# Expert groups of 256 rows in place of 512, with split weights fetched five groups ahead

### What does this kernel compute?

```python
logits = flat @ router_w.T                       # 8192 tokens, 8 experts
probs = jax.nn.softmax(logits, axis=-1)
topk_probs, topk_idx = jax.lax.top_k(probs, 2)   # two experts a token
topk_probs = topk_probs / (jnp.sum(topk_probs, axis=-1, keepdims=True) + 1e-09)
gates = ...                                      # the two weights, at their experts
h1 = jnp.einsum('nc,ehc->neh', flat, w1)         # 128 -> 341
h3 = jnp.einsum('nc,ehc->neh', flat, w3)
h = jax.nn.silu(h1) * h3
y = jnp.einsum('neh,ech->nec', h, w2)            # 341 -> 128
out = jnp.einsum('ne,nec->nc', gates, y)
```

### What does the change do?

A group has 256 rows, so `NG` becomes 71. Six weight buffers in place of three, eight row buffers in place of six; weights are asked for five groups ahead and rows four. The first two inner chunks of a group share one PSUM bank (256 columns each) for the gate and one for the value; one silu and one product handle both. The last chunk has a bank for its gate and value, with a silu and a product of its own. The rows' turning and the down-projection have one bank each in place of two. Some tiles of the attention stage (`wuT`, `w_raw`) move into the buffer `pf`, and `passed` and `leap` into one tile, to make room. `routed` keeps its size.

```diff
-        GS = HALF
+        GS = 2 * P
+        GJ = GS // P
         NG = (2 * NTOK + E * (GS - 1)) // GS
...
-        routed = nc.dram_tensor("routed", [NOROW + GS, ROW], F32, kind="Internal").ap()
+        routed = nc.dram_tensor("routed", [NOROW + HALF, ROW], F32, kind="Internal").ap()
...
-            NB = 3
-            NX = 6
-            xg = sb4("xg", [P, NX, 4, ROW])
+            NB = 6
+            NX = 8
+            NYG = 4
+            W_LEAD = NB - 1
+            X_LEAD = 4
+            xg = sb4("xg", [P, NX, GJ, ROW])
             wg = sb4("wg", [P, NB, WROW], F32R)
             xhi = sb4("xhi", [P, 2, GS], F32R)
             xlo = sb4("xlo", [P, 2, GS], F32R)
-            act1 = sb4("act1", [P, 2, GS])
+            act1 = sb4("act1", [P, 2, 2 * GS])
+            act2 = sb4("act2", [P, 2, GS])
             hT = sb4("hT", [P, 2, NF, GS])
-            yg = sb4("yg", [P, NB, 4, P])
-            m = {n: sem(n) for n in """x_turned x_high x_low up_ready silu_ready hid_ready down_ready down_drained""".split()}
+            yg = sb4("yg", [P, NYG, GJ, P])
+            m = {n: sem(n) for n in """x_turned x_high x_low up_ready silu_ready hid_ready last_up last_silu last_hid
+                down_ready down_drained""".split()}
             x_in = [sem(f"xg{u}_in") for u in range(NX)]
             w_in = [sem(f"wg{u}_in") for u in range(NB)]
-            y_out = [sem(f"yg{u}_out") for u in range(NB)]
+            y_out = [sem(f"yg{u}_out") for u in range(NYG)]
             low2 = 4 * HF
+            LASTN = FCH[-1][1]
+            assert NF == 3
+
+            def gate_bank(g):
+                return bank[3 * (g % 2)]
+
+            def value_bank(g):
+                return bank[3 * (g % 2) + 1]
+
+            def last_bank(g):
+                return bank[3 * (g % 2) + 2]
+
+            def turned(g):
+                return bank[6][:, 0:GS]
+
+            def down_bank(g):
+                return bank[7][:, 0:GS]
+
...
                     def rows_of(g):
                         row = sp.value_load(table[0:1, 0, g:g + 1], min_val=0, max_val=NOROW)
                         if g >= NX:
-                            sp.wait_ge(y_out[g % NB], 64 * ((g - NX) // NB + 1))
+                            sp.wait_ge(y_out[(g - NX) % NYG], 16 * GJ * ((g - NX) // NYG + 1))
                         sp.dma_start(xg[:, g % NX, :, :].rearrange("p j c -> p (j c)"),
-                                     routed[bass.ds(row, GS), :].rearrange("(p j) c -> p (j c)", j=4)).then_inc(x_in[g % NX], 16)
+                                     routed[bass.ds(row, GS), :].rearrange("(p j) c -> p (j c)", j=GJ)).then_inc(x_in[g % NX], 16)
 
                     def weights_of(g):
                         e = sp.value_load(table[0:1, 1, g:g + 1], min_val=0, max_val=E - 1)
@@ -2027,18 +2053,23 @@
                     rows_of(0)
                     weights_of(0)
                     rows_of(1)
+                    weights_of(1)
+                    for g in range(2, X_LEAD):
+                        rows_of(g)
+                    for g in range(2, W_LEAD):
+                        weights_of(g)
                     for g in range(NG):
-                        if g + 2 < NG:
-                            rows_of(g + 2)
-                        if g + 1 < NG:
-                            weights_of(g + 1)
+                        if g + X_LEAD < NG:
+                            rows_of(g + X_LEAD)
+                        if g + W_LEAD < NG:
+                            weights_of(g + W_LEAD)
...
                     def turn(g):
                         pe.wait_ge(x_in[g % NX], 16 * (g // NX + 1))
-                        if g >= 2:
-                            pe.wait_ge(m["x_low"], g - 1)
-                        for j in range(4):
-                            last = t.transpose(bank[6 + g % 2][:, j * P:(j + 1) * P], xg[:, g % NX, j, 0:P], ident[:, :])
+                        if g:
+                            pe.wait_ge(m["x_low"], g)
+                        for j in range(GJ):
+                            last = t.transpose(turned(g)[:, j * P:(j + 1) * P], xg[:, g % NX, j, 0:P], ident[:, :])
                         last.then_inc(m["x_turned"], 1)
 
-                    def up(g, f):
-                        if f == 0:
-                            pe.wait_ge(m["x_low"], g + 1)
-                            pe.wait_ge(w_in[g % NB], 16 * (g // NB + 1))
+                    def up(g, f, gate_to, value_to):
                         x_ = (xhi[:, g % 2, :], xlo[:, g % 2, :])
                         f0, n = FCH[f]
-                        u = NF * g + f
-                        if u >= 2:
-                            pe.wait_ge(m["hid_ready"], u - 1)
-                        mm3(bank[u % 2][0:n, :], [wg[:, g % NB, part * HF + f0:part * HF + f0 + n] for part in (0, 1)], x_, True, True)
-                        mm3(bank[2 + u % 2][0:n, :], [wg[:, g % NB, part * HF + f0:part * HF + f0 + n] for part in (2, 3)], x_, True, True
-                            ).then_inc(m["up_ready"], 1)
-
-                    def down(g, j0, j1):
-                        if j0 == 0:
-                            pe.wait_ge(m["hid_ready"], NF * (g + 1))
-                            if g >= 2:
-                                pe.wait_ge(m["down_drained"], g - 1)
-                        for j in range(j0, j1):
+                        mm3(gate_to, [wg[:, g % NB, part * HF + f0:part * HF + f0 + n] for part in (0, 1)], x_, True, True)
+                        return mm3(value_to, [wg[:, g % NB, part * HF + f0:part * HF + f0 + n] for part in (2, 3)], x_, True, True)
+
+                    def up_two(g):
+                        pe.wait_ge(m["x_low"], g + 1)
+                        pe.wait_ge(w_in[g % NB], 16 * (g // NB + 1))
+                        if g >= 2:
+                            pe.wait_ge(m["hid_ready"], g - 1)
+                        up(g, 0, gate_bank(g)[:, 0:GS], value_bank(g)[:, 0:GS])
+                        up(g, 1, gate_bank(g)[:, GS:2 * GS], value_bank(g)[:, GS:2 * GS]).then_inc(m["up_ready"], 1)
+
+                    def up_last(g):
+                        if g >= 2:
+                            pe.wait_ge(m["last_hid"], g - 1)
+                        up(g, 2, last_bank(g)[0:LASTN, 0:GS], last_bank(g)[0:LASTN, GS:2 * GS]).then_inc(m["last_up"], 1)
+
+                    def down(g):
+                        pe.wait_ge(m["hid_ready"], g + 1)
+                        pe.wait_ge(m["last_hid"], g + 1)
+                        if g:
+                            pe.wait_ge(m["down_drained"], g)
+                        for j in range(GJ):
                             for f, (f0, n) in enumerate(FCH):
-                                last = t.matmul(bank[4 + g % 2][:, j * P:(j + 1) * P], hT[0:n, g % 2, f, j * P:(j + 1) * P],
+                                last = t.matmul(down_bank(g)[:, j * P:(j + 1) * P], hT[0:n, g % 2, f, j * P:(j + 1) * P],
                                                 wg[0:n, g % NB, low2 + f * P:low2 + (f + 1) * P].bitcast(F32),
                                                 start=(f == 0), stop=(f == NF - 1))
-                        if j1 == 4:
-                            last.then_inc(m["down_ready"], 1)
+                        last.then_inc(m["down_ready"], 1)
 
                     turn(0)
                     turn(1)
                     for g in range(NG):
-                        up(g, 0)
+                        up_two(g)
                         if g:
-                            down(g - 1, 0, 2)
-                        up(g, 1)
-                        if g:
-                            down(g - 1, 2, 4)
-                        up(g, 2)
+                            down(g - 1)
+                        up_last(g)
                         if g + 2 < NG:
                             turn(g + 2)
-                    down(NG - 1, 0, 4)
+                    down(NG - 1)
...
                     def high(g):
                         act.wait_ge(m["x_turned"], g + 1)
                         if g >= 2:
-                            act.wait_ge(m["up_ready"], NF * (g - 1))
-                        a_.activation(xhi[:, g % 2, :], bank[6 + g % 2][:, :], ACT.Copy).then_inc(m["x_high"], 1)
-
-                    def silu(g, f):
-                        u = NF * g + f
-                        n = FCH[f][1]
-                        act.wait_ge(m["up_ready"], u + 1)
-                        if u >= 2:
-                            act.wait_ge(m["hid_ready"], u - 1)
-                        a_.activation(act1[0:n, u % 2, :], bank[u % 2][0:n, :], ACT.Silu).then_inc(m["silu_ready"], 1)
+                            act.wait_ge(m["last_up"], g - 1)
+                        a_.activation(xhi[:, g % 2, :], turned(g), ACT.Copy).then_inc(m["x_high"], 1)
+
+                    def silu_two(g):
+                        act.wait_ge(m["up_ready"], g + 1)
+                        if g >= 2:
+                            act.wait_ge(m["hid_ready"], g - 1)
```

(56 more changed lines are left out.)

### What does the profiler show before the change?

One profiled execution on the slowest core, in us unless ns is written; L12 is line 12 of the kernel. 1 busy time (PEld: TensorE's weight loads), 2 busy tenths in 40 slices (PEclk: granted clock), 3 DMA queues, 4 the chain that ended last, 5 costly groups with the idle time before them and its releaser, 6 DMA issues. The chain is left out here.

```text
span 2304.0 us, 39775 instructions
## 1 busy us (share of the span) xinstructions
PE 2113.4 (92%) x11828; PEld 1717.4 (75%) x11828; DVE 1663.2 (72%) x4276; ACT 1297.6 (56%) x2671; POOL 1525.8 (66%) x1446
## 2 busy tenths in 40 slices
PE   4699999999978999999999999999999994899993
PEld 2366666666756888888888888888888883788883
DVE  3789988898757777877877778778877784344444
ACT  3667676666414666666666666666666662333331
POOL 2678778877723666686785876867868767355551
PEclk9988999898968999999999999999999996999995
DMA  1960000000000001010010100100101001555545
GB/s 42 388 222 10 10 10 1 10 1 1 19 19 10 2 2 26 1 44 3 7 39 1 39 7 4 42 2 10 37 1 40 6 5 50 191 197 194 194 164 219
DMA packets 135401, 130.93 MB, mean 57 GB/s; under 512 B 82885, under 2 KB 101359, under 8 KB 135190
## 3 DMA queue, kind: packets, MB, share of 16 engines
q1 hardware_dynamic: 124950, 107.12, 15.2%
q0 software_dynamic: 9088, 17.07, 2.2%
q10 hardware_dynamic: 1152, 4.19, 0.4%
HBM read 64.78 MB, written 65.10 MB: 56 GB/s over the span
## 5 line engine op out<-in xcount | busy, mean ns | idle before, releaser
L1295 POOL TENSOR_TENSOR plo<-pf,phi 128x512 fp32r<-128x512 f32 (+1 forms) x640 | 751.9, 1186 | 339.0 <-ACT phi L1541 308.2
L1539 ACT ACTIVATE pf<-psum 128x512 f32<-128x512 f32 (+1 forms) x640 | 357.1, 558 | 411.5 <-PE psum L1372 309.3
L1541 ACT ACTIVATE phi<-psum 128x512 fp32r<-128x512 f32 (+1 forms) x640 | 355.1, 555 | 0.0
L1702 DVE CUSTOM_DVE_ANT_0 psum<-psum,ahead_wide 128x128 f32<-128x128 f32 (+3 forms) x512 | 246.8, 503 | 69.3 <-PE psum L1425 64.9
L1370 PE MATMUL psum<-phi,x_tok 128*128 128x512 f32 (+1 forms) x640 | 265.8, 415 | 2.9 <-POOL plo L1295 2.9
L2042 POOL DMA_INDIRECT chosen<-yg,xg x156 | 153.5, 984 | 152.8 <-DVE yg L2154 114.6
L1425 PE MATMUL psum<-xT,qT 128*128 128x512 f32 (+3 forms) x768 | 244.8, 347 | 4.2 <-DVE peak L1702 3.4
L1370 PE MATMUL psum<-qT,xT 128*128 128x512 f32 (+1 forms) x640 | 237.7, 371 | 2.0 <-ACT phi L1541 1.2
L1372 PE MATMUL psum<-phi,x_tok 128*128 128x512 f32 (+1 forms) x640 | 237.7, 371 | 0.0
L1371 PE MATMUL psum<-plo,x_tok 128*128 128x512 f32 (+1 forms) x640 | 237.7, 371 | 0.0
L1371 PE MATMUL psum<-qT,xT 128*128 128x512 f32 (+1 forms) x640 | 236.5, 369 | 0.0
(11 more groups left out here) (304 smaller groups left out, 5234.1 us busy)
## 6 DMA issues: line engine op xcount, KB each, us to landing
wg<-turned_w SPq DMA_DIRECT2D x39, 874.0 KB
routed<-empty SPq DMA_DIRECT2D x1, 34056.0 KB, 95.6
xg<-routed SPq DMA_DIRECT2D x39, 264.0 KB
qT<-nmax SPq DMA_DIRECT2D x512, 0.5 KB
y<-chosen SPq DMA_DIRECT2D x8, 1024.0 KB, 10.3
turned_w<-wT SPq DMA_DIRECT2D x8, 874.0 KB, 4.4
x_in_sb<-in_x SPq DMA_DIRECT2D x8, 512.0 KB, 3.4
out<-o_st ACTq DMA_DIRECT2D x8, 512.0 KB, 5.4
```

Source lines behind the costliest of these rows:

```text
L1295: g_.tensor_tensor(plo[:, T % RP, 0:n], pf[:, T % RF, 0:n], phi[:, T % RP, 0:n].bitcast(F32), ALU.subtract).then_inc(a["low_ready"], 1)
L1539: s_.activation(pf[:, T % RF, 0:n], bank[T % RS][:, 0:n], ACT.Exp)
L1541: s_.activation(phi[:, T % RP, 0:n], bank[T % RS][:, 0:n], ACT.Exp).then_inc(a["high_ready"], 1)
L1702: last = v.tensor_tensor_reduce(out=source[:, col:col + n], in0=source[:, col:col + n], in1=ahead_wide[:, HALF - n:HALF], scale=1.0, scala ...
```

### How long did it take before?

| what | before |
|---|---|
| time, median of 3 | 2306.8 us |
| the profiled execution's span | 2304.0 us |
| TensorE busy, whole span | 2113.4 us (92%) |
| matmuls of the expert stage start / end (timeline) | 1967.02 us / 2254.26 us |
| TensorE busy from 2050 to 2100 us, granted clock | 50.00 us, 1.00 |
| VectorE, ScalarE, GpSimd busy in that stretch | 23.42, 15.92, 26.79 us |
| DMA share and rate in that stretch | 0.57, 193 GB/s |
| DMA rate in slices of 0.4 us as the stage's first groups are served | up to 454 GB/s |
| one scatter on GpSimd (`chosen`), mean, 156 of them | 984 ns |
| last scatter issued / first read of `chosen` issued | 2259.64 us / 2264.92 us |

### Did it help?

The edit saved 1.1% of the run time.

The changed kernel takes 2279.76 us (median of four runs, 2276.68 to 2283.13) where the kernel before takes 2305.64 us beside it (four runs, 2304.10 to 2308.01). The ratio is 0.9887, 95% interval 0.9873 to 0.9901: 25.9 us faster, and clear of the uncertainty.

What follows compares the result with a forecast made beforehand. The matmul engine was taken to bound the expert stage: about 15 us saved there and 4 us in the tail, less 1.5 us for the table, net about 17.5 us. Predicted 2289 us, 2274 to 2306 at 8 in 10.

Steps and rivals of the forecast that it cites:

- fewer rows at an unchanged price a row: Expert stage, paced by the matmul engine: 71 groups of 256 are 18,176 rows in place of 19,968, a tenth less.
- the period of a group: Expert stage: a new group takes 3.81 us, from up-projections, 1.25 for down and 0.18 for two transposes.
- the price of the up-projections: Within a group of the expert stage: 18 matmuls at 0.122 us plus 0.18 us for switches.
- The transposes: Within a group of the expert stage: two transposes take 0.18 us.
- the stretch of the expert matmuls: Expert stage: 285.5 us for 39 groups becomes 270 us for 71, removing about 15 us.
- the shorter tail: After the expert matmuls: half a group's down and two of four scatters fewer on the path, about 4 us saved.
- The table: Before the expert stage: the table of groups is built over nearly twice the entries, costing about 1.5 us.
- the transfers do not bind: Expert stage: weights, rows and results need 3.4 us a group, 89% of 3.81, so transfers stay the rival.
- the way to a slower kernel: Expert-stage transfers: rate falls to about 270 GB/s, group 4.26 us, stage 302, kernel about 2321 us; slower given 0.11.
- five groups ahead hide the latency: Expert-stage weight requests: a lead of five groups hides latency, but not a lack of bandwidth; no size given.

### Why was the prediction right or wrong?

Forecast were 2289 us with a range of 2274 to 2306; measured were 2279.76 us, beside 2305.64 for the kernel before. The direction and the cause were right; the gain, 25.9 us, was taken for about 17.5.

**Right: fewer rows at an unchanged price a row are the gain.** The forecast said that TensorE sets the pace of the expert stage, and that rounding each expert up to 256 rows leaves 18,176 rows to compute in place of 19,968. The main cause is shown by putting the rows back alone: with 78 groups of 256, the same 19,968 rows, the kernel took 2308.0 us beside 2306.1 for the kernel before (ratio 1.0004, 0.9993 to 1.0015), where 71 groups take 2279.8. The timelines say the same: two groups of 256 take 7.36 us, one of 512 took 7.32.

**Mis-sized: the period of a group.** It was put together as 3.81 us and is 3.68 (3.69 in the mean of the stage). The term that was off is the price of the up-projections: 18 matmuls at 0.122 us and 0.09 us for each of two switches between kinds of matmul, 2.38 us. The rows of two 256-column matmuls in the attention stage give 0.12 us, with two decimals; the third digit stands in no row. In the changed kernel the two up parts take 1.49 + 0.79 = 2.28 us: the switches cost the 0.09 us that was forecast, and the matmuls behind them 0.117 us each. The transposes took 0.13 us and not 0.18. By this the stretch of the expert matmuls became 22.5 us shorter where about 15 were forecast, which is most of the distance between the gain forecast and the gain measured. In a sum that is multiplied by 71, the second decimal of a row is already 0.7 us: the distance should have been taken over ten matmuls in place of two, or as half of the 0.233 us between two 512-column matmuls of the stage itself.

The Trainium skill, in "TensorE: Matmul & The Clock Gate", section "Wait — 56ns, not 53.3ns?", gives the distance of back-to-back matmuls at the full clock as columns / 2.4 GHz plus about 2.5 ns, measured there with another number format; by that figure, an estimate for 256 columns is 109 ns. This case's float32r matmuls are a little slower, 117 ns at 256 columns, and the measurement decides.

**Mostly right: the edges of the stage.** About 4 us were expected from the shorter tail. From the last matmul to the first read of the results it is 6.7 us in place of 10.7. The table, over nearly twice the entries, was expected to cost 1.5 us, and that term was right: the chain on VectorE that builds it takes 6.5 us (1944.85 to 1951.39) in place of 5.1 (1944.51 to 1949.65). What the forecast left out is the opening behind it. From the table's last entry to the first up-matmul it is 14.8 us in place of 17.6 (14.4 to 14.9 in the seven profiles with groups of 256 rows), so the up-matmuls start 1.0 us earlier in spite of the longer table. The second group's rows, which are turned before the first up-matmul, are there 3.9 us after their request in place of 5.5, with half the bytes.

**Right, by a small margin: the transfers do not bind.** The forecast had them at 89% of the period, and named as the way to a slower kernel that smaller packets and fuller queues bring their rate down. The DMA share measured is 0.94, but with 39% of the weight bytes the period stayed 3.69 us at a share of 0.60. The rate did not fall: the queue of weights and rows, for which the forecast had worked out 336 GB/s when busy from the kernel before, moved 8.77 MB in 92.0% of the stage's first 25 us (1970 to 1995 us), 381 GB/s, and 331 GB/s by the same reckoning from 2020 to 2200 us. Over all queues it was 379 GB/s at the opening, and then the 315 that is asked for. On this the Trainium skill, "DMA: Bandwidth & Descriptors", section "Where 436 GB/s comes from", puts the limit of one core's share of HBM at about 358 GB/s. This trace, with one core running, does not agree: 379 GB/s over these 25 us, of which 351 are loads and the rest mostly scatters, and in the first 10 us of them the loads alone moved 3.90 MB, which is 390 GB/s.

**Missed: the lead and the banks are not extras.** The forecast said only that five groups ahead hide the latency, and did not price their absence. With weights one group ahead, as in the kernel before, the changed kernel took 2323.5 us, slower than before the change: a set of weights lands 5.1 us after its request in the median, and the three buffers let the request leave only about 4.5 us before TensorE is ready for it. Before the change the same lead gave 8.7 us. Two groups ahead gave 2285.7 us, with waits left in 12 of 70 groups: a set landed after 6.3 us in the median, and its request left 6.9 us, at the least 4.6, before TensorE was ready, since requests for rows that waited for the scatters held it up in the same order of issue (95.7 us of such waits in 240 us). With the banks and the order as before and the lead kept, the period is 3.94 us and the kernel took 2298.3: the down-projection stands only six matmuls behind the last chunk and waits 0.15 us for its product in each group, and there is one more switch. With both undone, and the rows' lead with them, that is with groups of 256 rows alone, the kernel took 2330.0 us. The fewer rows are the whole gain, and the two other parts are what lets it through.

**Open.** With less weight traffic the kernel's median was 2274.7 us, 5 us under the changed kernel, although its expert stage in the trace is as long (265.1 against 264.8 us). Whether the rows' lead of four is needed, and any lead of weights between two and five, was not run.

### What carries over to other kernels?

Smaller work groups save the rounding, but every lead that is counted in groups shrinks with them: work out in microseconds what a lead of n groups leaves, and compare it with the time from request to landing under load, not with the bandwidth. The same holds for the work that covers an engine-to-engine chain: here half the columns left 0.15 us of it bare until two chunks were put together. A lead is also only as long as its request is early: one that stands behind a waiting request leaves with it, so the time at which it leaves is to be read from the trace. A cheap run that puts only the amount of work back tells whether a change with several parts gains by the amount or by the arrangement.

### What did the runs show of the hardware?

- A steady DMA share of 0.94 did not slow TensorE: with 315 GB/s moved the period is 3.69 us in the mean, and with 169 GB/s, at a share of 0.60, it is 3.69 us too.
- The time that one set of weights needs depends on its size and on what else is in flight: 3.0 us in the median for the w1 part alone (349 KB, five ahead), 5.1 us for the whole 895 KB one ahead, 6.3 us two ahead. The Trainium skill, "DMA: Bandwidth & Descriptors", section "Anatomy of one DMA — SWDGE (gpsimd) path", gives about 2.0 us plus bytes / 436 GB/s for one transfer by another way of issue. By that page's figures, 2.8 us and 4.1 us are estimates for the two sizes; the first is near the 3.0 us measured, and the second lies under the 5.1 and 6.3 us measured.
- With weights one group ahead the granted clock fell to 0.50 in three groups after waits of TensorE of 2.0 to 2.2 us, and did not in the group of 2205.45 us after another wait of 2.2 us.
